# ScalarE in place of VectorE for the first block of transposed probabilities

## What was changed

In each turn ScalarE first evicts the first block of tile `it-1` with an Identity activation; VectorE copies only the second block, where there is one. VectorE now waits for the exponential (`s_ex`) by itself before it uses the row sums.

```diff
@@ vector_program
             i = it - 1
             if 0 <= i < NT:
-                for bg in range(ngrp[i]):
-                    j0, j1 = bg * 8, min(i + 1, bg * 8 + 8)
-                    v.wait_ge(s_ptt, cgrp[i] + bg + 1)
-                    if bg == 0 and i > 0:
-                        v.wait_ge(s_pv, i)
-                    v.tensor_copy(PT2[:, j0 * 128:j1 * 128], ps_T[:, 0:(j1 - j0) * 128]).then_inc(s_pte, 1)
+                v.wait_ge(s_ex, i + 1)
+                if ngrp[i] == 2:
+                    v.wait_ge(s_ptt, cgrp[i] + 2)
+                    v.tensor_copy(PT2[:, 1024:128 * (i + 1)], ps_T[:, 0:128 * (i - 7)]).then_inc(s_pte, 1)
                 ch.link(v.reciprocal(rrec[:, i:i + 1], rsum[:, i:i + 1]))
@@ scalar_program
         for it in range(NT + 5):
+            i = it - 1
+            if 0 <= i < NT:
+                s.wait_ge(s_ptt, cgrp[i] + 1)
+                s.wait_ge(s_pv, i)
+                s.activation(PT2[:, 0:128 * min(i + 1, 8)], ps_T[:, 0:128 * min(i + 1, 8)],
+                             AF.Identity).then_inc(s_pte, 1)
             i = it - 4
```

## The computation

```python
n1 = _layernorm(x, ln1_w, ln1_b)
rw = _gating(n1.reshape(b * t, c), smha_sim, smha_gates, MIN_ATT).reshape(b, t, -1)
q = jnp.einsum('btc,ech,bte->bth', n1, q_proj, rw)
...
scores = jnp.einsum('bth,bsh->bts', q, k) * scale
scores = jnp.where(causal, scores, -jnp.inf)
attn = jnp.einsum('bts,bsh->bth', jax.nn.softmax(scores, axis=-1), v)
attn_out = jnp.einsum('bth,ehc,bte->btc', attn, o_proj, rw)
hs = x + attn_out
n2 = _layernorm(hs, ln2_w, ln2_b)
rw2 = _gating(n2.reshape(b * t, c), moe_sim, moe_gates, MIN_MOE).reshape(b, t, -1)
```

## Baseline

| | us |
|---|---|
| median of three runs | 2568.1 |
| lowest and highest of the three | 2460.85, 2624.41 |
| the profiled execution, its own time | 2459.21 |
| its span on the slowest core | 2457.5 |
| TensorE busy | 2120.1 (86%) |
| VectorE busy | 1145.1 (47%) |
| ScalarE busy | 736.0 (30%) |
| GpSimd busy | 308.5 (13%) |

### Its profile

How to read it: one execution, slowest core, us unless ns; L and a number is a source line. 1 busy time by engine, 2 the same in 40 slices (tenths; PEclk the granted TensorE clock), 3 DMA queues, 4 the chain that set the end, 5 groups by cost and what they waited for, 6 DMA issues and landing times.

```text
span 2457.5 us, 34142 instructions; the slowest of 8 cores (2441.2 to 2457.5 us)
## 1 busy us (share of the span) xinstructions
PE 2120.1 (86%) x11840; PEld 1057.6 (43%) x11840; DVE 1145.1 (47%) x1888; ACT 736.0 (30%) x1095; POOL 308.5 (13%) x672
## 2 busy tenths in 40 slices
PE   3799798999999984568578656999999999999996
PEld 1354354444444432345345334444444444444442
DVE  3444676666666666564564565222211222122245
ACT  2466564433322311331311454311111111111122
POOL 2300332100000044221220111000000000000023
PEclk9899899999999987689899888999999999999998
DMA  6366763422222194200000600311213121111024
GB/s 171 48 169 177 227 209 129 125 71 79 75 69 69 44 141 70 48 35 1 35 35 1 103 1 1 69 35 35 37 33 69 18 52 35 35 35 35 35 91 149
DMA packets 98598, 177.93 MB, mean 72 GB/s; under 512 B 31728, under 2 KB 46080, under 8 KB 98432
## 3 DMA queue, kind: packets, MB, share of 16 engines
q0 software_dynamic: 64512, 66.68, 15.8%
q1 hardware_dynamic: 33920, 109.06, 13.5%
HBM read 199.88 MB, written 25.17 MB: 92 GB/s over the span
## 4 chain that ended last, share of the span: by engine, by line
PE 75%; DVE 9%; issue 6%; ACT 4%; DMA 3%; POOL 2%; DVEq 0%; POOLq 0%; ACTq 0%; SPq 0%
PE ps_m L988 16%; PE ps_h L595 9%; PE ps_i5a L909 9%; PE ps_i5b L909 9%; PE ps_y L625 8%; PE ps_qkv L430 7%; PE ps_pj L650 6%; DVE bst L1008 4%; PE ps_o L517 2%; PE ps_s L491 2%; PE ps_om L893 2%; PE ps_w L554 1%; ACT n1b L1594 1%; DMA bq_pp<-L_attn_b_qkv 1%; DMA xr<-x_sc 1%
## 5 line engine op out<-in xcount | busy, mean ns | idle before, releaser
L1417 DVE SCALAR_TENSOR_TENSOR X<-ps_m,rw_tm,X 128x512 f32<-128x512 f32 x256 | 191.1, 750 | 651.2 <-PE ps_m L988 651.2
L988 PE MATMUL ps_m<-w2b,hm 128*128 128x512 bf16 x2048 | 447.5, 379 | 1.9 <-DVE X L1417 1.9
L988 PEld LDWEIGHTS ps_m<-w2b,hm 128*128 128x128 bf16 x2048 | 200.0, 98 | 244.3 <-issue 3.2
L625 PE MATMUL ps_y<-w2c,hf 128*128 128x512 bf16 x1024 | 233.0, 385 | 18.9 <-DVE X L1186 18.9
L909 PE MATMUL ps_i5a<-q_fm,w1b 128*128 128x512 bf16 x1024 | 236.1, 384 | 7.6 <-ACT hm L1647 7.6
L595 PE MATMUL ps_h<-q_fm,w1c 128*128 128x512 bf16 x1024 | 236.7, 383 | 1.4 <-ACT w1c L1528 1.4
L909 PE MATMUL ps_i5b<-q_fm,w1b 128*128 128x512 bf16 x1024 | 231.4, 379 | 1.7 <-ACT hm L1647 1.7
L1647 ACT ACTIVATE hm<-ps_i5a 128x1024 bf16<-128x1024 f32 x64 | 65.5, 1023 | 535.1 <-PE ps_i5a L909 535.0
L1186 DVE TENSOR_TENSOR X<-X,ps_y 128x512 f32<-128x512 f32 x224 | 152.6, 687 | 127.0 <-PE ps_y L625 126.7
L650 PE MATMUL ps_pj<-wqkv,n1b 128*128 128x384 bf16 x1024 | 191.4, 341 | 17.0 <-DVE acc L1219 15.6
L430 PE MATMUL ps_qkv<-n_fm,wbuf 128*128 128x512 bf16 x768 | 180.7, 393 | 17.7 <-DVE n_fm L1025 10.1
(11 more groups left out here) (303 smaller groups left out, 2246.8 us busy)
## 6 DMA issues: line engine op xcount, KB each, us to landing
wabs<-L_ffn_W SPq DMA_DIRECT2D x64, 512.0 KB, 5.0
tw<-L_ffn_W SPq DMA_DIRECT2D x64, 512.0 KB, 3.8
w1b<-L_ffn_w POOLq DMA_DIRECT2D x8, 2048.0 KB, 14.1
w2b<-L_ffn_w POOLq DMA_DIRECT2D x8, 2048.0 KB, 13.5
xs<-L_attn_x SPq DMA_DIRECT2D x8, 1024.0 KB, 8.9
xin<-L_attn_x POOLq DMA_DIRECT2D x16, 512.0 KB, 7.0
x_sc<-xin POOLq DMA_DIRECT2D x16, 512.0 KB, 6.3
xr<-x_sc SPq DMA_DIRECT2D x16, 512.0 KB, 3.9
```

The lines of the kernel that those rows point to most:

```text
L625: ins = t.matmul(ps_y[k % 3][:], hf[n % 2][:, ic * 512 + u * 128:ic * 512 + (u + 1) * 128], w2c[c % 2][:, ic * 1024 + half * 512:ic * 1024 ...
L988: ins = t.matmul(ps_m5[k % 4][:], hm[n % 2][:, ic * 512 + u * 128:ic * 512 + (u + 1) * 128], w2b[:, o + ic * 1024 + half * 512:o + ic * 10 ...
L1417: v.scalar_tensor_tensor(dd, ps_m5[k % 4][:], rw2_tm[:, i * 8 + e:i * 8 + e + 1], dd, ALU.mult, ALU.add).then_inc(s_mev, 1)
```

## On the chip

New time over old: 0.9954, so close to no change.

| | before | after |
|---|---|---|
| ratio after to before, 95% interval | | 0.9954 [0.994, 0.9968] |
| undisturbed runs, us | 2455.78 to 2460.85 | 2447.11, 2447.94, 2447.94 |
| median of all seven runs, us | 2460.43 | 2649.65 |
| the profiled execution, its own time, us | 2459.21 | 2447.11 |
| its span on the slowest core, us | 2457.5 | 2445.2 |

The kernel became faster by 0.46%, about 11 us. The median of all seven runs says nothing of the change: in four of the seven runs after, one die showed a granted clock of 0.79 to 0.85 where the other had 0.95, and those runs are left out of the ratio.

The account below looks back on a forecast made before the run. It took the order of waits, no engine being full, to set the pace in the expert-weighted attention. Gains of 7 and 7 us, less about 2 given back, took 2459.2 to 2447 us, range 2435 to 2461.

Parts of the forecast that it names:

- TensorE's wait for the first copy: Expert-weighted attention, eight two-block tiles: TensorE waits 30.1 us for VectorE's copies; ending it earlier gives 14 us.
- The two turns behind a gating: Expert-weighted attention: first block out at 1474.6 on ScalarE against 1477.97 on VectorE, 3.4 us, twice, 7 us.
- The six ordinary turns with two blocks: Expert-weighted attention: first block out at about 1469.7 on ScalarE against 1470.9 on VectorE, about 1.1 us, six times, 7 us.
- About 2 us were to be given back: Expert-weighted attention: later start of the exponential, and VectorE finishing its row maximum before the residual add, cost about 2 us.
- the sum: Whole kernel: the profiled 2459.2 us less 12 gives 2447 us.
- The eight turns with one block: Expert-weighted attention, the other eight tiles: no second block waits, so no gain expected.
- The way to the other side: ScalarE's turn becomes the loop; its 1.02 us eviction delays normalization and exponential in all 16 turns: 2475 us.

## Afterwards

### Why the prediction was right

The main cause: the stage works in turns, one for each tile of 128 queries, and in turns 9 to 16 TensorE writes two blocks of transposes into the same buffer, one after the other. The first block waited on VectorE behind work that it did not need, the row maximum of the next tile and, in turns 9 and 13, the gating. TensorE could not write the second block meanwhile. The change puts the eviction on ScalarE, where it stands ahead of the row maximum and behind only the first part of the gating, and TensorE's wait fell from 30.1 to 19.6 us over eight turns. In turns 9 to 15 TensorE was also busy for 54.0 us in place of 56.6 on the slowest cores, with the same matmuls at a higher granted clock. The stage became 11.3 us shorter, mean of eight cores, and the kernel's time changed by a ratio of 0.9954 [0.994, 0.9968]. That it is the place in the queue and not the relief of VectorE is shown: with both copies left on VectorE, the first one merely made ahead of the row maximum, the ratio was 0.9957 [0.9938, 0.9976]; with the eviction on ScalarE as in the change but behind the normalization of the turn, it was 1.0051 [1.0029, 1.0072]. The Trainium skill, page "PSUM — Partial Sum Buffer", section on engine and sequencer instructions, says that the queues of ScalarE, VectorE and GpSimd are strict first-in, first-out; the traces agree: before, the first copy followed the row maximum and ended 0.6 us behind it in both turns shown, one behind a gating and turn 14.

Point by point:

- It named TensorE's wait for the first copy as what the change removes, and put the prediction at 2447 us. The undisturbed runs took 2447.11 to 2447.94.
- The two turns behind a gating were to give 3.4 us each. They gave 3.17 and 3.98 on the slowest cores, 2.9 and 3.7 as means of eight. With only these two evictions on ScalarE the ratio was 0.9971 [0.9949, 0.9992], and the two turns were 2.75 and 3.45 us shorter.
- The six ordinary turns with two blocks were to give 1.1 us each. Four (turns 10, 11, 12 and 14) gave 0.66, 0.80, 0.93 and 1.20. The fifth, turn 15, gave 2.89, of which about 1.6 is the clock: its eight matmuls of the output projection took 3.46 us before and 1.89 after. On the two of eight cores where they took 1.89 us before as well, the turn gave 1.3. The sixth gave nothing and lost 0.8: in turn 16 there is no next row maximum for VectorE to do first, and TensorE's wait grew from 1.08 to 1.89 us. That the six are alike was a step that missed: without the clock they gave about 4 us in place of 7.
- About 2 us were to be given back, by a later exponential and by VectorE's row maximum ahead of the residual add. Neither was seen. The exponential of turn 14 started 4.54 us after the first block, as before (4.53), since the eviction filled time in which ScalarE waited for GpSimd (13.9 us before, 5.5 after); of turns 10, 11, 12 and 14 only turn 11 had it later, by 0.4 us. The residual add waited last for TensorE's product and not for VectorE in 15 of 16 turns. As means of eight cores 0.3 us went back in the tail besides turn 16, and 0.4 in turns 1 to 8, where the wait for a DMA transfer scatters by more than that.
- That the sum met the measured time to within a microsecond is in part luck. As means of eight cores the eight turns gave 12.0 us in place of 14, and 0.7 us in place of 2 was given back: two misses that nearly cancel.
- On the profiled slowest cores the tail gave back 4.0 us, 0.8 in turn 16 and about 3 in the first expert matmuls, at a granted clock of 0.92 in that stretch against 0.97. This is mostly a matter of which core was slowest: in both kernels three of the eight cores took 2 to 3 us longer there than the other five (63.5 to 64.4 us against 61.5 to 61.6 before, 65.0 to 65.6 against 62.4 to 62.6 after), and the slowest core was one of the five before and one of the three after. Why the clock differs between cores stays open.
- The eight turns with one block were to give nothing: 61.31 us before, 61.38 after on the slowest cores.
- The way to the other side was that ScalarE's turn becomes the loop, so that the eviction delays the normalization and the exponential in all 16 turns, to 2475 us. It did not come about in the change. With the eviction moved behind the normalization the kernel took 2475.6 us, but not by that sum: turns 1 to 8 took 61.0 us as means of eight cores (60.1 before), and the loss came in the turns with two blocks and behind them, from longer waits of TensorE and its lower clock. The exponential did start later there, 5.44 us after the first block in turn 14 in place of 4.53.

What ScalarE adds over a mere reordering on VectorE is the gating turns: there VectorE is held by the gating chain, and TensorE waited 7.8 and 7.6 us for its copy when it was only reordered, against 6.2 and 6.0 us with ScalarE, and the turns were 2.0 and 2.1 us longer than with the change. In the ordinary turns 10 to 12 the reordering alone was better, by 0.5 to 0.8 us each. Each gains where its engine is free first. A kernel with ScalarE in the two gating turns and the reordered copy in the others was not run.

### What to carry to other kernels

When one engine waits for a small eviction, look at what stands ahead of that eviction in its engine's queue, before asking which engine is faster: here a copy of 0.68 us was replaced by one of 1.06 us on another engine, and TensorE got its buffer 1.2 us earlier. Place the moved instruction in the new queue by the same rule: ahead of the instruction that waits for something slow, so that it fills that wait; one place behind it, with the same eviction, the kernel took some 13 us more than before the change. Count such a gain turn by turn, since the turns at the end of a pipeline lack the work that caused the wait.

### What the runs showed of the hardware that was not expected

TensorE's clock added to small changes of its waits, in both directions. With ScalarE's eviction moved behind the normalization, the waits were 3.46 to 3.86 us in three successive turns (1.90 to 2.06 before the change); the granted clock there was 0.83 in place of 1.00, so part of the time at the lower of the two levels of 1.2 and 2.4 GHz. Eight matmuls of 512 columns behind such a wait, in turn 14, took 0.40 us each (3.21 us for eight) in place of 0.24. From turn 9 to the first matmul of the second expert product TensorE was busy 10.8 us longer for the same matmuls, where its waits for the first block had grown by 6.1 us; the kernel lost about 13 us. With the change, the two turns behind turn 13 ran at 1.00 in place of 0.93.

The length of the wait alone did not decide the clock. In the kernel before, TensorE waited 2.3 us in turn 15 on all eight cores; on two of them the eight matmuls behind that wait took 1.89 us, on the slowest core 3.46. With waits of 0.97 to 1.24 us in the ordinary turns of the changed kernel all eight cores kept the shorter time. What else decides it stays open.
